# Dense features carried in the spare rows of layer 1's operands, and a new order of the Gram and layer steps

**Profile.** One profiled execution on the slowest core, in us unless ns is written; L12 is line 12 of the kernel. 1 busy time (PEld: TensorE's weight loads), 2 busy tenths in 40 slices (PEclk: granted clock), 3 DMA queues, 4 the chain that ended last, 5 costly groups with the idle time before them and its releaser, 6 DMA issues.

```text
span 115.7 us, 2489 instructions
## 1 busy us (share of the span) xinstructions
PE 97.7 (84%) x1008; PEld 83.7 (72%) x1008; DVE 67.2 (58%) x106; ACT 60.0 (52%) x107; POOL 73.6 (64%) x92
## 2 busy tenths in 40 slices
PE   4928949997989889796999997978899699797992
PEld 4917728785656657475999996966798698696980
DVE  5397499998989898970257049031037621459111
ACT  0527464799894959626568236235436333154120
POOL 2777777777786777777777777677677660027000
PEclk9999999999999999999999999999999999999999
DMA  2799999999955599511222122122112110000000
GB/s 49 222 264 271 246 263 261 254 240 246 243 127 166 138 356 321 117 45 47 54 69 50 45 68 51 45 54 60 51 51 68 45 45 23 0 6 0 6 0 1
DMA packets 7933, 13.50 MB, mean 117 GB/s; under 512 B 3337, under 2 KB 4361, under 8 KB 7794
## 3 DMA queue, kind: packets, MB, share of 16 engines
q1 hardware_dynamic: 5618, 8.62, 28.5%
q0 software_dynamic: 2304, 4.72, 16.0%
HBM read 13.34 MB, written 0.00 MB: 115 GB/s over the span
## 4 chain that ended last, share of the span: by engine, by line
PE 60%; DVE 20%; ACT 6%; issue 5%; DMA 5%; SPq 1%; DVEq 0%; ACTq 0%
PE acc L544 24%; PE wide L572 12%; PE acc L617 10%; DVE mask L412 6%; DMA raw<-tbl_in 5%; DVE pairsT L472 4%; DVE lo L422 4%; PE bank L552 3%; ACT embT L316 3%; PE bank L639 3%; DVE pairsT L466 2%; PE acc L585 2%; PE acc L601 2%; DVE folded L460 2%; PE bank L629 2%
## 5 line engine op out<-in xcount | busy, mean ns | idle before, releaser
L293 POOL DMA_INDIRECT rows<-tbl_in,idx x72 | 70.0, 972 | 23.2 <-issue 21.6
L412 DVE TENSOR_TENSOR mask<-idsb,wide 125x2048 fp32r<-125x2048 int32 (+1 forms) x16 | 31.9, 2016 | 4.8 <-PE acc L544 2.9
L544 PE MATMUL acc<-mask,hi 125*128 125x512 f32 x64 | 26.5, 436 | 5.7 <-DVE mask L412 3.2
L544 PE MATMUL acc<-mask,lo 125*128 125x512 f32 x64 | 25.1, 412 | 2.3 <-DVE lo L422 2.3
L316 ACT ACTIVATE embT<-bank 128x512 f32<-128x512 f32 (+2 forms) x19 | 18.2, 1007 | 8.7 <-PE bank L552 8.7
L544 PEld LDWEIGHTS acc<-mask,hi 125*128 125x128 f32 x64 | 13.0, 205 | 10.9 <-issue 4.8
L544 PEld LDWEIGHTS acc<-mask,lo 125*128 125x128 f32 x64 | 12.7, 199 | 6.1 <-DVE lo L422 3.5
L572 PE MATMUL wide<-embT 128*64 128x54 f32 x512 | 16.2, 223 | 0.9 <-ACT embT L360 0.9
L572 PEld LDWEIGHTS wide<-embT 128*64 128x64 f32 x512 | 15.4, 138 | 1.7 <-issue 1.3
L460 DVE COPY_PREDICATED folded<-other,wide 128x208 f32<-128x208 int32 x16 | 6.0, 389 | 15.3 <-ACT folded L371 15.3
L617 PE MATMUL acc<-pairsT,w_sb 128*128 128x128 f32 x96 | 11.4, 277 | 2.1 <-DVE pairsT L472 2.1
(11 more groups left out here) (47 smaller groups left out, 84.8 us busy)
## 6 DMA issues: line engine op xcount, KB each, us to landing
raw<-tbl_in SPq DMA_DIRECT2D x8, 448.0 KB
idsb<-ids_row_in SPq DMA_DIRECT2D x8, 256.0 KB, 8.5
rows<-tbl_in,idx POOLq DMA_INDIRECT x72, 6.1
w_sb<-w1p_in SPq DMA_DIRECT2D x1, 1024.0 KB
w_sb<-W_top_in SPq DMA_DIRECT2D x1, 512.0 KB
raw<-tbl_in SPq DMA_DIRECT2D x8, 52.0 KB
dense_sb<-r_dense_features_in SPq DMA_DIRECT2D x1, 256.0 KB, 7.9
w1a<-W_top_in SPq DMA_DIRECT2D x1, 256.0 KB, 2.6
```

What stands on the lines that cost most here:

```text
L293: pool.indirect_dma_start(out=rows[:, t, n, :], out_offset=None, in_=tables[f], in_offset=bass.IndirectOffsetOnAxis(ap=idx[:, t, f:f + 1], ...
L412: nc.vector.tensor_tensor(mask[:, part[0]:part[-1] + 1, :], idsb[0:TP, m, :][:, None, :].to_broadcast(shape), row_ps[:, part[0]:part[-1] + ...
L544: last = nc.tensor.matmul(dst, part[t % 2][:, r * D:(r + 1) * D], mask[:, r, :], start=(n == 0), stop=(n == len(order) - 1))
```

**Timings so far.**

| | before |
|---|---|
| time, median of 3 runs | 116.86 us (116.49 to 118.12) |
| the profiled execution's own time | 117.5 us |
| its span in the profile | 115.7 us |
| busy TensorE (matmul) | 97.7 us, 84% |
| busy VectorE | 67.2 us, 58% |
| busy ScalarE | 60.0 us, 52% |
| busy GpSimd | 73.6 us, 64% |
| of the chain that ended last: TensorE, VectorE, ScalarE, issue, DMA | 60%, 20%, 6%, 5%, 5% |
| granted TensorE clock, mean | 1.00 |

**Task.**

```python
def _L0_rec_ref(dense_features, sparse_values):
    B, F, D = (2048, 26, 128)
    sd = jnp.einsum('bfd,bd->bf', sparse_values, dense_features)
    ss = jnp.einsum('bfd,bgd->bfg', sparse_values, sparse_values)
    iu, ju = jnp.triu_indices(F, k=1)
    pairs = ss[:, iu, ju]
    return jnp.concatenate([dense_features, sd, pairs], axis=1)
...
z = _L0_rec_ref(r_dense_features, e)       # e[b, f] = tbl_f[ids[b, f]]
h = jnp.concatenate([z, r_dense_features], axis=1)
h = jnp.maximum(h @ W_top1 + b_top1, 0.0)  # 607 x 512
h = jnp.maximum(h @ W_top2 + b_top2, 0.0)  # 512 x 256
y = h @ W_top3                             # 256 x 1
```

**Change tried.** The dense features no longer have matmuls of their own. Layer 1's four chunks have unused rows: 5 of every 32 (27 vectors in 32 slots), and the last 64 rows of chunk 3. The host lays the dense features out for these 128 rows, in the column order of the pairs (`dense_rows`), and the weights' two dense parts beside the packed pair weights (`w1p`, `w1q`). Five transfers put the features into `pairsT`, which now has a buffer for every tile; one VectorE addition over all of `w1_sb` adds `w1q`. The copies of the pairs write 27 partitions of each 32. `denseT` is loaded already transposed. The move of gathered fields out of PSUM now runs with the field innermost. In `steps`, the Gram of tile 1 stands right behind that of tile 0, layer 2 of tile 2 behind the Gram of tile 3, layer 3 of tile 2 between the two halves of the last layer 1, and most of tile 3's field groups behind layer 1 of tile 2. The two `keep_busy(6)` are gone and `keep_busy(3)` is `keep_busy(2)`.

```diff
--- before.py
+++ after.py
...
-LAST_ROWS = SLOTS * (MERGED - 4 * (KC - 1))
+SPARE_ROWS = SLOTS - NV
+DENSE_FIRST = SLOTS * (MERGED % 4)
+DENSE_PLACES = [(KC - 1, DENSE_FIRST, P - DENSE_FIRST)]
+DENSE_PLACES += [(k // 4, SLOTS * (k % 4) + NV, SPARE_ROWS) for k in range(MERGED)]
...
-LAST_DVE_MOVES = [QUADRANTS[:6], QUADRANTS[:7]]
-LAST_ACT_MOVES = [QUADRANTS[6:8], QUADRANTS[7:11]]
-LAST_POOL_MOVES = [QUADRANTS[8:], QUADRANTS[11:]]
+LAST_DVE_MOVES = [QUADRANTS[:6], QUADRANTS[:6]]
+LAST_ACT_MOVES = [QUADRANTS[6:9], QUADRANTS[6:11]]
+LAST_POOL_MOVES = [QUADRANTS[9:], QUADRANTS[11:]]
...
+def dense_places():
+    out = [(chunk, row + i) for chunk, row, count in DENSE_PLACES for i in range(count)]
+    return out[:D]
...
+        pairsT = sb("pairsT", [P, TILES, KC, 4, NJ])
         w1_sb = sb("w1_sb", [P, KC, H1])
-        w1a = sb("w1a", [P, H1])
-        w1b = sb("w1b", [P, H1])
-        w1d = sb("w1d", [P, H1])
+        w1_more = sb("w1_more", [P, KC, H1])
...
-            ("gram", 0, 0), ("fields", 1, 3), ("fields", 1, 4), ("gram", 0, 1), ("layer1 dense", 0, 0),
-            ("layer1 dense", 0, 1), ("gram", 1, 0), ("fields", 2, 0), ("layer1", 0, 0), ("layer1", 0, 1),
-            ("gram", 1, 1), ("layer2", 0, 0), ("layer2", 0, 1), ("layer1 dense", 1, 0), ("layer1 dense", 1, 1),
-            ("layer1", 1, 0), ("layer1", 1, 1), ("fields", 2, 1), ("layer3", 0, 0), ("layer2", 1, 0),
-            ("layer2", 1, 1), ("fields", 2, 2), ("fields", 2, 3), ("layer3", 1, 0), ("fields", 2, 4),
-            ("layer1 dense", 2, 0), ("layer1 dense", 2, 1), ("gram", 2, 0), ("gram", 2, 1), ("fields", 3, 0),
-            ("fields", 3, 1), ("layer1", 2, 0), ("layer1", 2, 1), ("fields", 3, 2), ("layer2", 2, 0),
-            ("layer2", 2, 1), ("layer1 dense", 3, 0), ("layer1 dense", 3, 1), ("fields", 3, 3), ("layer3", 2, 0),
-            ("fields", 3, 4), ("fields", 3, 5), ("gram", 3, 0), ("gram", 3, 1), ("layer1", 3, 0), ("layer1", 3, 1), ("layer2", 3, 0),
-            ("layer2", 3, 1), ("layer3", 3, 0)]
-        BANK = ("dense", "fields", "layer2", "layer3")
+            ("gram", 0, 0), ("fields", 1, 3), ("fields", 1, 4), ("gram", 0, 1), ("gram", 1, 0), ("gram", 1, 1),
+            ("fields", 2, 0), ("layer1", 0, 0), ("layer1", 0, 1), ("fields", 2, 1), ("layer2", 0, 0), ("layer2", 0, 1),
+            ("fields", 2, 2), ("layer1", 1, 0), ("layer1", 1, 1), ("layer3", 0, 0), ("fields", 2, 3), ("fields", 2, 4),
+            ("layer2", 1, 0), ("layer2", 1, 1), ("gram", 2, 0), ("gram", 2, 1), ("layer3", 1, 0), ("fields", 3, 0),
+            ("layer1", 2, 0), ("layer1", 2, 1), ("fields", 3, 1), ("fields", 3, 2), ("fields", 3, 3), ("fields", 3, 4),
+            ("fields", 3, 5),
+            ("gram", 3, 0), ("gram", 3, 1), ("layer2", 2, 0), ("layer2", 2, 1), ("layer1", 3, 0), ("layer3", 2, 0),
+            ("layer1", 3, 1), ("layer2", 3, 0), ("layer2", 3, 1), ("layer3", 3, 0)]
+        BANK = ("fields", "layer2", "layer3")
...
-            dst = embT[:, t * P:(t + 1) * P, G0 + group[0]:G0 + group[0] + len(group)].rearrange("p b f -> p f b")
-            return dst, bank[:, n, 0:len(group) * P].rearrange("p (f b) -> p f b", b=P)
+            dst = embT[:, t * P:(t + 1) * P, G0 + group[0]:G0 + group[0] + len(group)]
+            return dst, bank[:, n, 0:len(group) * P].rearrange("p (f b) -> p b f", b=P)
...
-            dst = pairsT[t % 2][SLOTS * x:SLOTS * (x + 1), 0:KX[x], s, cols]
-            return dst, folded[t % 2][SLOTS * s:SLOTS * (s + 1), x:x + 4 * KX[x] - 3:4, s % PAIR, cols]
+            dst = pairsT[SLOTS * x:SLOTS * x + NV, t, 0:KX[x], s, cols]
+            return dst, folded[t % 2][SLOTS * s:SLOTS * s + NV, x:x + 4 * KX[x] - 3:4, s % PAIR, cols]
...
+                if m == NM - 2:
+                    sp.dma_start(w1_sb[:, :, :], w1p.rearrange("p (k n) -> p k n", k=KC)).then_inc(w1_in, 16)
                 if m == 1:
-                    sp.dma_start(dense_sb[:, :, :], dense.rearrange("(t p) d -> p t d", p=P)).then_inc(dense_in, 16)
+                    sp.dma_start(denseT[:, :], dense_cols).then_inc(dense_in, 16)
                     with nc.allow_non_contiguous_dma(reason="a small mask laid on partitions"):
                         sp.dma_start(other[:, :], other_rows).then_inc(other_in, 16)
-            sp.wait_ge(hi_ready, NM - 1)
-            sp.dma_start(w1a[:, :], w1[0:D, :]).then_inc(w1_in, 16)
-            sp.dma_start(w1b[:, :], w1[D + F + F * (F - 1) // 2:, :]).then_inc(w1_in, 16)
-            sp.dma_start(w1_sb[:, :, :], w1p.rearrange("p (k n) -> p k n", k=KC)).then_inc(w_in, 16)
+                if m == 4:
+                    for x in range(4):
+                        first, last = SLOTS * x + NV, SLOTS * (x + 1)
+                        sp.dma_start(pairsT[first:last, :, 0:KX[x], :, :].rearrange("p t k s j -> p t (k s j)"),
+                                     dense_rows[first:last, :, 0:KX[x] * P]).then_inc(dense_placed, 16)
+                    sp.dma_start(pairsT[DENSE_FIRST:P, :, KC - 1, :, :].rearrange("p t s j -> p t (s j)"),
+                                 dense_rows[DENSE_FIRST:P, :, (KC - 1) * P:KC * P]).then_inc(dense_placed, 16)
+            sp.dma_start(w1_more[:, :, :], w1q.rearrange("p (k n) -> p k n", k=KC)).then_inc(w1_in, 16)
...
-                if kind == "dense":
-                    src = bank[:, bank_no(step) % 2, :]
-                    wait_bank_full(act, step)
-                    nc.scalar.activation(denseT[:, :].rearrange("p (g v j) -> p g v j", j=NJ, v=PAIR), by_column(src),
-                                         ACT.Copy)
-                    move_bank(step, embT[:, :, 0], src)
+                if kind == "base":
+                    act.wait_ge(dense_in, 16)
+                    nc.scalar.activation(embT[:, :, 0], denseT[:, :], ACT.Copy).then_inc(base_moved, 1)
...
-                        nc.vector.tensor_tensor(w1d[:, :], w1a[:, :], w1b[:, :], ALU.add).then_inc(w1d_ready, 1)
+                        nc.vector.tensor_tensor(w1_sb[:, :, :], w1_sb[:, :, :], w1_more[:, :, :],
+                                                ALU.add).then_inc(w1_ready, 1)
...
-                        keep_busy(3)
+                        keep_busy(2)
...
-                elif kind == "layer1 dense":
-                    if t == 0:
-                        pe.wait_ge(w1d_ready, 1)
-                        pe.wait_ge(match_moved, NM)
-                    else:
-                        pe.wait_ge(h1_moved[k], t)
-                    for o in (2 * k,) if t == TILES - 1 else (2 * k, 2 * k + 1):
-                        nc.tensor.matmul(acc[k][:, o % 2, :], w1d[:, o * P:(o + 1) * P],
-                                         denseT[:, t * P:(t + 1) * P],
-                                         start=(o % 2 == 0), stop=False)
                 elif kind == "layer1" and t == TILES - 1:
                     if k == 0:
-                        pe.wait_ge(fold_done, QUARTERS * t + 2)
-                        keep_busy(6)
-                        for o in (1, 3):
-                            nc.tensor.matmul(last_layer1_out(o), w1d[:, o * P:(o + 1) * P],
-                                             denseT[:, t * P:(t + 1) * P], start=True, stop=False)
+                        pe.wait_ge(h1_moved[0], t)
+                        pe.wait_ge(h1_moved[1], t)
                         pe.wait_ge(act_placed, t + 2)
                         pe.wait_ge(dve_placed, t + 2)
                         pe.wait_ge(last_pool_placed, 2)
-                        for o in LAST_LAYER1_ORDER:
-                            for g in range(KC):
-                                last = nc.tensor.matmul(last_layer1_out(o), w1_sb[:, g, o * P:(o + 1) * P],
-                                                        pairsT[t % 2][:, g, :, :].rearrange("p s j -> p (s j)"),
-                                                        start=False, stop=(g == KC - 1))
-                            last.then_inc(last_h1_full, 1)
+                    for o in LAST_LAYER1_ORDER[2 * k:2 * k + 2]:
+                        for g in range(KC):
+                            last = nc.tensor.matmul(last_layer1_out(o), w1_sb[:, g, o * P:(o + 1) * P],
+                                                    pairsT[:, t, g, :, :].rearrange("p s j -> p (s j)"),
+                                                    start=(g == 0), stop=(g == KC - 1))
+                        last.then_inc(last_h1_full, 1)
                 elif kind == "layer1":
-                    if t == 2 and k == 0:
-                        pe.wait_ge(fold_done, QUARTERS * t + 1)
-                        keep_busy(6)
-                    if t == 0:
-                        pe.wait_ge(w_in, 16 * 5)
-                        pe.wait_ge(spare_ready, 2)
+                    if t == 0 and k == 0:
+                        pe.wait_ge(dense_placed, 16 * 5)
+                        pe.wait_ge(w1_ready, 1)
+                    else:
+                        pe.wait_ge(h1_moved[k], t)
 
```

(56 more changed lines are left out.)

**Forecast.** TensorE's queue bounds the kernel after the matching, then GpSimd's gathers once dense matmuls go; the last layer 1 starts 3.45 us earlier, less 0.45 for layer 3 of tile 2: 3.0 us off, 113.9 us, range 112.6 to 116.5.

**Outcome.** New time over old: 1.014, so slower.

The changed kernel takes 119.12 us (median of 5 runs, 118.68 to 120.51) against 116.86 us: a ratio of 1.014, 95% interval 1.0084 to 1.0196. It is slower, by 1.6 us by that ratio (2.3 us between the medians), where 3 us less was forecast; 119.12 us lies outside the range.

What follows compares the result with a forecast made beforehand.

Steps and rivals of the forecast that it cites:

- TensorE would reach Gram 2 about 5 us earlier: TensorE after the table matching: without dense matmuls and most filler, Gram 2 starts near 78 us instead of 83.2.
- the gathers would then bound the kernel: After layer 1 of tile 2 ends at 89.2 us, GpSimd's gathers set the pace; 5 us gained are worth 3.3.
- the last gather lands 2.5 us after its start: End of GpSimd's gathers: the last is issued at 93.8 us and lands at 96.3 us.
- layer 2 of tile 2 fits behind the last Gram: TensorE behind the last Gram: layer 2 of tile 2 fills its wait for the placements.
- layer 3 of tile 2 costs the last layer 1 some 0.45 us: Last layer 1: layer 3 of tile 2 in its middle gives back 0.45 of the 3.45 us gained.
- GpSimd issues the last at 93.8 us: Last gather: issued at 93.8 us, so the last Gram starts at 97.1 us instead of 100.36.
- nothing in the matching phase would move: Table matching, ending at 52.9 us: unchanged, since the added transfers find buffers loaded ahead.
- the strongest way to the other side: Last Gram onward: idle TensorE's matmuls turn slow, losing 2 to 3 us; kernel 116.4 us; chance of within 2%: 0.34.
- 7 us in which TensorE would have some eight transposes to do: Ahead of the last Gram: TensorE idles from 90.1 to 97 us but for some eight transposes, without old fillers.
- way from the last landing to the Gram: From landing at 96.3 us, a transpose and a move (0.3 and 0.4 us), then the last Gram at 97.1.
- the way from the Gram to layer 1: Placements end about 6.6 us after the last Gram's start; last layer 1 starts near 103.6 us instead of 107.06.

**Why the prediction was wrong.**

**The main cause.** The change takes work off TensorE and ScalarE, and so makes the kernel wait for the gathers ahead of the last Gram, which it did not do before. Two things then cost time, about equally. First, TensorE idles for 4.0 us in that wait, its clock falls to 0.50 (1.2 GHz) from 97.2 to 104 us, and the last Gram takes 5.78 us instead of 3.94. With filler matmuls in the gaps the clock stayed at 1.00 there, the Gram took 3.94 us and the kernel 117.57 us, a ratio to the kernel before of 1.0014 instead of 1.014. Second, the gathers end 2.4 us later, 1.4 us of which come from one gather held by the new VectorE addition of 128x2048 weights; with that addition cut to 16 columns, which leaves most of the second dense term out, the ratio was 1.0026 (117.56 us). With both the kernel took 115.75 us, a ratio of 0.9897, the sum of the two gains.

**What held.** That TensorE would reach Gram 2 about 5 us earlier: 78.37 us against 83.2. That the gathers would then bound the kernel: the chain that ended last is now 61% GpSimd. That the last gather lands 2.5 us after its start: 2.48 us. That layer 2 of tile 2 fits behind the last Gram: TensorE's wait there is 0.50 us. That layer 3 of tile 2 costs the last layer 1 some 0.45 us: it costs 0.53 us between the two halves.

**The step that failed first: "GpSimd issues the last at 93.8 us".** The number was read from the trace of the kernel before and taken over as it stood, and the forecast said that nothing in the matching phase would move. The last gather started at 96.22 us. The trace splits the 2.4 us: 1.38 us at 52.4 us under the weights' addition, and 1.12 us in three gathers between 10 and 21 us (1.71, 1.11 and 1.12 us long instead of 0.94), less 0.1 us from an earlier start. The addition stood in the diff, four times as large as the old one; the forecast gave it no price, which was right for VectorE and wrong for GpSimd. The three early holds are no certain part of the change: each ended 0.8 us behind a subtraction of SBUF operands, and how long one lasts depends on which moment of it a gather meets. They summed to 0.1 to 2.2 us over the executions traced of the changed kernel and its variants, all with the same transfers, and with the addition in place the last gather started anywhere from 95.28 to 96.73 us. The kernel before with one more addition also had 1.05 us of them, though its code is unchanged until 50 us; the one trace that the forecast rested on had none. The matching phase did not set the end: the first Gram started at 55.15 us against 54.15, but between 52.95 and 55.02 us in the variants, and Gram 2 came early all the same.

The Trainium skill, "SBUF — State Buffer", section "Who interferes with whom", says that a VectorE instruction with two SBUF inputs contends with a GpSimd instruction that reads SBUF, and that the order of issue decides which of two blocks. The traces agree as far as it goes: gathers were held by subtractions and additions of two SBUF operands and not by mask operations with one operand in PSUM (0.94 us), and a gather already running when such an addition began was not held (0.94 us at 51.15 us). The held gathers ended 0.8 us behind VectorE's operation.

**The step that failed second: the clock, named but left out of the sum.** The forecast gave it as the strongest way to the other side, 2 to 3 us and 116.4 us, and put the likeliest case on a full clock. Against the trace with the gaps filled it is 2.1 us: 1.6 from the Gram's start to the last layer 1 (8.26 instead of 6.65 us), and 0.45 from the last transpose to the Gram (1.26 instead of 0.81 us). The fillers returned 1.5 us of time. The size was about right and the weight was not: the forecast itself listed 7 us in which TensorE would have some eight transposes to do, and still counted the last Gram and what follows at full clock. The six traces of the new order agree: with that gap left open or only partly used (the changed kernel as it is, with the addition cut, with layer 2 of tile 2 moved back into the gap, and with the fillers of the kernel before put back, 119.23 us) the clock was at 0.50 in the last Gram, or in its first 2 to 4 us (4.91 to 5.97 us for the Gram), and with the gap filled (two kernels) it was at 1.00 (3.94 us). The Trainium skill, "TensorE: Matmul & The Clock Gate", section "HAM oscillation — how this bites in real kernels", describes the same pattern, a wait for a DMA between groups of matmuls after which the next group starts cold; the trace agrees, with the last Gram at 5.78 instead of 3.94 us.

**The sum again, in spans.** Forecast 112.7 us, found 117.6. Of the 4.9 us between them, later gathers are 2.4, the slower way from the last landing to the Gram 0.5 (1.30 instead of 0.8 us), the way from the Gram to layer 1 1.8 (8.26 instead of 6.5 us, of which the half clock is 1.6), and the tail 0.2.

**What the same addition did in the old order.** The kernel before with an addition as large had, in its trace, its last gather at 96.33 us, yet its last Gram started at 100.38 us and its span was 115.7 us, as without it: TensorE still had layer 2, dense matmuls and transposes to do until then. Without the addition the last gather landed at 96.3 us, 3 us ahead of the transpose at 99.34 that uses it. The new order spends this slack. That the old order never pays for the addition is not shown: the time with it was 117.89 us against 117.2, a ratio of 1.0112 (1.0032 to 1.0193).

**What stays open.** With full clock and the addition cut the kernel was 1.0% faster than before, not 2.5%. Its traced execution had its last gather at 96.00 us, with 2.2 us of early holds, but it was the longest of six (117.22 us; the median is 115.75), so its holds do not tell what the median execution lost by them. A kernel freed of those holds was not tried, and how much of the 1.5% left would come back stays open.

**What to carry to other kernels.**

When a change frees the engine that bounds a kernel, look at the stream that it will wait for next, and price every moved or enlarged instruction on that stream too: here VectorE's 2.29 us addition was free on VectorE and cost 1.4 us on GpSimd's gathers. Read how long the freed engine will stand still before its last expensive stage; if it is TensorE, keep matmuls running in the gap or put the idle time where nothing follows that sets the end. A number taken from one trace as a fixed point, such as the start of the last gather, deserves a range of its own.

**What the runs showed of the hardware that was not expected.**

- A gather issued by GpSimd that starts inside a VectorE addition or subtraction of two SBUF operands ends 0.80 to 0.83 us behind that operation, or after its usual 0.94 us if that is later: 1.00 to 1.98 us for gathers held by the 1.22 us subtractions, depending on where they met them, and 2.32 us under the 2.29 us addition. The one exception in eight traces began 0.02 us after the subtraction (9.66 against 9.64 us, with layer 2 moved back): the gather took 0.95 us, and the subtraction 1.28 us.
- The granted clock is not complete in every profile. The mean of the kernel before is given as 1.00, yet the 22 fillers at its start, transposes of 128x128, took 4.96 us (eight such transposes took 1.09 us at 87 us), and its first eight matmuls with the tables 3.78 us, as they did after, where the clock of those matmuls is given as 0.50. That the clock was low there too is inferred from these durations. The pace of equal instructions told more than the column.
- Moving gathered fields out of PSUM with the field as the innermost index of the write took ScalarE 0.75 us for 128x512 instead of 1.11 us; the chain that ended last runs through GpSimd's gathers, so this shows in busy time.
